# AFM forward pass: spare rows of five extra units go to DRAM and back by SP transfers

### What does this kernel compute?

```python
embeds = emb_table[jnp.arange(F)[None, :], sx]                 # 512 x 26 x 64, gathered
bi = embeds[:, i1, :] * embeds[:, i2, :]                       # 512 x 325 x 64
a = jax.nn.relu(jnp.einsum('bpd,da->bpa', bi, att_w_W) + att_w_b)
scores = jnp.einsum('bpa,ao->bpo', a, att_d_W) + att_d_b
w = jax.nn.softmax(scores, axis=1)
att_out = jnp.sum(w * bi, axis=1)
x = jnp.concatenate([att_out, dx], axis=-1)                    # 512 x 77
x = (x - mu) * jax.lax.rsqrt(var + EPS) * bn_gamma + bn_beta   # mu, var over the batch
x = jax.nn.relu(x @ w1 + b1)                                   # 256, then 128, then 64
...
out = jax.nn.sigmoid(x @ wf + bf)
```

### What does the change do?

The spare rows of the last five extra units are stored from `emb` to a DRAM tensor, `extra_rows`, and loaded into `emb` as rows of the extra unit, both by SP. These units are then turned like any other. The turning back, the copies `stage`, `rows_again`, `left_factor` and `spread_columns` are gone for them, and `spread_extra` stays for the first five main units. DVE zeroes the five units' rows of `emb` at the start. SP's program has the transfers between those of the diagonal. The turns have other places. The main units whose rows are stored for the five are, with the extra units that divide them into groups: 4 and 6-9; 10 and 12-14; 15-16 and 18-20; 21-22 and 24-25; 26-28 and 30.

```diff
+KEPT = tuple(tuple(g for g in (tuple(v for v in MAIN_AT[NEEDS[n - 1] + (n > 1):NEEDS[n] + 1] if a < v < b)
+                               for a, b in zip((-1,) + EXTRA_AT, EXTRA_AT)) if g) for n in range(1, len(EXTRA_AT)))
...
+        extra_rows = nc.dram_tensor("extra_rows", (NS, C, KM * SPARE, H * D), F32, kind="Internal").ap()
...
-        TURN_AT = {1: (0, "T"), 2: (0, "U"), 3: (1, "A"), 4: (1, "U"), 5: (1, "C"), 6: (2, "T"), 7: (2, "C"), 9: (3, "C"),
-                   11: (4, "E"), 12: (4, "E"), 13: (5, "P"), 15: (6, "B"), 17: (7, "P"), 21: (9, "P"), 22: (10, "S")}
+        TURN_AT = {1: (0, "T"), 2: (0, "U"), 3: (1, "A"), 4: (1, "U"), 5: (1, "C"), 6: (2, "P"), 7: (2, "B"), 8: (3,
+                   "S"), 9: (3, "C"), 10: (4, "U"), 11: (4, "P"), 12: (5, "S"), 13: (5, "P"), 15: (6, "B"), 17: (7,
+                   "C"), 21: (9, "P"), 22: (9, "E"), 28: (13, "S"), 29: (13, "S")}
         for v in range(8, NU):
             TURN_AT.setdefault(v, (v // 2 - 1, "T"))
-        UNTURN_AT = {5: (1, "B"), 11: (4, "P"), 17: (7, "T"), 23: (10, "S"), 29: (13, "T"), 31: (15, "S")}
-        STAGE_AT = {5: (1, "P"), 11: (3, "E"), 17: (6, "U"), 23: (9, "U"), 29: (12, "B"), 31: (14, "P")}
-        LATE_EXP = (3, 9, 14)
+        UNTURN_AT, STAGE_AT = (1, 'B'), (1, 'P')
+        LATE_EXP = (3, 14)
...
-            for b in range(LAST - 1):
+            def diagonal(b):
                 sp.wait_ge(compact_ready, b + 1)
...
                 for c in range(C):
                     diag_piece(sp.dma_start, b, c, diag_ready)
+            def bring_rows(n):
+                s, x = divmod(n, UE)
+                for group in KEPT[n - 1]:
+                    v0, v1 = group[0], group[-1] + 1
+                    k = 2 * MAIN_AT.index(v0) - s * KM
+                    sp.wait_ge(gathered[MAIN_AT.index(v1 - 1)], 2 * H * 16)
+                    for v in group[:-1]:
+                        sp.wait_ge(gathered[MAIN_AT.index(v)], 2 * H * 16)
+                    for c in range(C):
+                        sp.dma_start(extra_rows[s, c, k * SPARE:(k + 2 * len(group)) * SPARE, :].rearrange(
+                                         "(k q) d -> q k d", q=SPARE),
+                                     emb[Q * c + F:Q * (c + 1), 2 * v0:2 * v1, :, :].rearrange(
+                                         "q k h d -> q k (h d)")).then_inc(extra_kept, 16)
+                sp.wait_ge(pads_made, len(EXTRA_AT) - 1)
+                sp.wait_ge(extra_kept, 16 * C * sum(len(g) for g in KEPT[:n]))
+                v = EXTRA_AT[n]
+                for c in range(C):
+                    sp.dma_start(emb[Q * c:Q * c + F, 2 * v:2 * v + 2, :, :].rearrange("f k h d -> f k (h d)"),
+                                 extra_rows[s, c, 2 * x * F:2 * (x + 1) * F, :].rearrange(
+                                     "(k f) d -> f k d", f=F)).then_inc(extra_loaded[n - 1], 16)
+            diagonal(0)
+            bring_rows(1)
+            bring_rows(2)
+            diagonal(1)
+            bring_rows(3)
+            diagonal(2)
+            bring_rows(4)
+            diagonal(3)
+            bring_rows(5)
...
             def turn(v):
-                if v in EXTRA_AT:
-                    pe.wait_ge(rows_back, EXTRA_AT.index(v) + 1)
+                if v == EXTRA_AT[0]:
+                    pe.wait_ge(rows_back, 1)
+                elif v in EXTRA_AT:
+                    pe.wait_ge(extra_loaded[EXTRA_AT.index(v) - 1], 16 * C)
                 else:
                     pe.wait_ge(gathered[MAIN_AT.index(v)], 2 * H * 16)
...
+            for v in EXTRA_AT[1:]:
+                nc.vector.memset(emb[:, 2 * v:2 * v + 2, :, :], 0.0).then_inc(pads_made, 1)
```

More of the change, by code:

```diff
@@ L45 @@
 MAIN_AT = tuple(v for v in range(NU) if v not in EXTRA_AT)
-LEFT, DIRECT = EXTRA_AT[2:4], EXTRA_AT[4:]
-COLUMNS = LEFT + DIRECT
-TURNED = tuple(v for v in range(NU) if v not in COLUMNS)
 NEEDS = tuple(s * UM + ((x + 1) * 2 * F - 1) // (2 * SPARE) for s in range(NS) for x in range(UE))
+KEPT = tuple(tuple(g for g in (tuple(v for v in MAIN_AT[NEEDS[n - 1] + (n > 1):NEEDS[n] + 1] if a < v < b)
+                               for a, b in zip((-1,) + EXTRA_AT, EXTRA_AT)) if g) for n in range(1, len(EXTRA_AT)))
 BLOCKS = ((0, 6), (6, 12), (12, 18), (18, 24), (24, 28), (28, 32))
@@ L125, in afm_kernel @@
         emb = sb("emb", [128, 2 * NU, H, D])
-        extra_t = sb("extra_t", [128, NS, C, KM * SPARE])
+        extra_t = sb("extra_t", [128, C, 2 * (NEEDS[0] + 1) * SPARE])
         extra_stage = sb("extra_stage", [128, 2, C, Q])
@@ L175, in afm_kernel @@
         rows_back = sem("rows_back")
-        columns_ready = sem("columns_ready")
-        left_ready = sem("left_ready")
+        pads_made = sem("pads_made")
+        extra_kept = sem("extra_kept")
+        extra_loaded = [sem(f"extra_loaded{n}") for n in range(1, len(EXTRA_AT))]
         turned = sem("turned")
@@ L334, in turn @@
             def turn(v):
-                if v in EXTRA_AT:
-                    pe.wait_ge(rows_back, EXTRA_AT.index(v) + 1)
+                if v == EXTRA_AT[0]:
+                    pe.wait_ge(rows_back, 1)
+                elif v in EXTRA_AT:
+                    pe.wait_ge(extra_loaded[EXTRA_AT.index(v) - 1], 16 * C)
                 else:
                     pe.wait_ge(gathered[MAIN_AT.index(v)], 2 * H * 16)
-                if v - 2 in DIRECT:
-                    pe.wait_ge(rows_back, EXTRA_AT.index(v - 2) + 1)
-                elif v >= 2:
+                if v >= 2:
                     pe.wait_ge(prod_ready, (v - 1) * 2)
@@ L350, in unturn @@
             def unturn(v):
-                pe.wait_ge(staged, EXTRA_AT.index(v) + 1)
+                pe.wait_ge(staged, 1)
                 pe.wait_ge(prod_ready, (v - 1) * 2)
@@ L392, in pool_batch @@
                 pe.wait_ge(diag_ready, (b + 1) * 16 * C)
-                if 2 * q + 1 in COLUMNS:
-                    pe.wait_ge(rows_back, EXTRA_AT.index(2 * q + 1) + 1)
                 if q == 10:
@@ L397, in pool_batch @@
                 elif q == 12:
-                    pe.wait_ge(rows_back, len(EXTRA_AT))
+                    pe.wait_ge(prod_ready, NU * 2)
                 elif q > 0:
@@ L431, in at_place @@
             def at_place(p, place):
-                for v in at(UNTURN_AT, p, place):
-                    unturn(v)
+                if UNTURN_AT == (p, place):
+                    unturn(EXTRA_AT[0])
                 for v in at(TURN_AT, p, place):
-                    if v in TURNED:
-                        turn(v)
+                    turn(v)
                 for q in POOL_AT.get((p, place), ()):
@@ L493, in spread @@
             def spread(v):
-                act.wait_ge(turned, TURNED.index(v) + 1)
+                act.wait_ge(turned, v + 1)
                 src = tr_ps[v % 2][:, 0:X * Q].rearrange("p (x j) -> p x j", j=Q)
@@ L500, in spread_extra, with stage @@
             def spread_extra(v):
-                s, k = divmod(2 * MAIN_AT.index(v), KM)
+                k = 2 * MAIN_AT.index(v)
                 src = tr_ps[v % 2][:, 0:X * Q].rearrange("p (k c j) -> p k c j", c=C, j=Q)[:, :, :, F:Q]
-                dst = extra_t[:, s, :, k * SPARE:(k + 2) * SPARE].rearrange("p c (k q) -> p k c q", q=SPARE)
+                dst = extra_t[:, :, k * SPARE:(k + 2) * SPARE].rearrange("p c (k q) -> p k c q", q=SPARE)
                 nc.scalar.copy(dst, src).then_inc(extra_ready, 1)
[L507 to L527, removed]
+            def stage():
+                act.wait_ge(extra_ready, NEEDS[0] + 1)
+                nc.scalar.copy(extra_stage[:, :, :, 0:F],
+                               extra_t[:, :, 0:2 * F].rearrange("p c (k j) -> p k c j", j=F)).then_inc(staged, 1)
             def rows_again(v):
-                act.wait_ge(unturned, EXTRA_AT.index(v) + 1)
+                act.wait_ge(unturned, 1)
                 nc.scalar.copy(emb[:, 2 * v:2 * v + 2, :, :].rearrange("p k h d -> p (k h d)"),
                                tr_ps[v % 2][:, 0:2 * 128]).then_inc(rows_back, 1)
[L534 to L538, removed]
             def relu(u, r):
@@ L556, in at_place @@
             def at_place(p, place):
-                for v in at(UNTURN_AT, p, place):
-                    rows_again(v)
+                if UNTURN_AT == (p, place):
+                    rows_again(EXTRA_AT[0])
                 for v in at(TURN_AT, p, place):
[L560 to L564, removed]
+                    spread(v)
+                    if v in MAIN_AT[:NEEDS[0] + 1]:
                         spread_extra(v)
[L566 to L569, removed]
+                if STAGE_AT == (p, place):
+                    stage()
             nc.scalar.preload_act_table(ACT.Exp)
@@ L689, in _ @@
             nc.vector.memset(att_skew[:, :, :], 0.0).then_inc(zeros_made, 1)
+            for v in EXTRA_AT[1:]:
+                nc.vector.memset(emb[:, 2 * v:2 * v + 2, :, :], 0.0).then_inc(pads_made, 1)
             def products(v):
[L692 to L698, removed]
```

(8 more changed lines are left out.)

### What does the profiler show before the change?

How to read it: one execution, slowest core, us unless ns; L and a number is a source line. 1 busy time by engine, 2 the same in 40 slices (tenths; PEclk the granted TensorE clock), 3 DMA queues, 4 the chain that set the end, 5 groups by cost and what they waited for, 6 DMA issues and landing times.

```text
span 180.3 us, 4515 instructions
## 1 busy us (share of the span) xinstructions
PE 170.6 (95%) x1868; PEld 78.5 (44%) x1868; DVE 139.2 (77%) x181; ACT 126.6 (70%) x228; POOL 99.2 (55%) x113
## 2 busy tenths in 40 slices
PE   6998399999999999999999999999999999999985
PEld 6993123332333323334343434343435343549961
DVE  6232936767879798789989899978899999959751
ACT  8714366968697877978687888777986688564244
POOL 3777777777777777777777777777740000000000
PEclk9999789999999999999999999999999999999999
DMA  0321110111111421111511111501111300000000
GB/s 19 76 36 25 29 28 23 35 25 26 32 26 32 68 41 33 22 29 31 81 33 22 29 28 32 86 24 28 33 22 22 40 4 2 0 4 0 7 0 0
DMA packets 15612, 5.10 MB, mean 28 GB/s; under 512 B 13580, under 2 KB 13915, under 8 KB 15592
## 3 DMA queue, kind: packets, MB, share of 16 engines
q0 software_dynamic: 3328, 3.41, 9.1%
q1 hardware_dynamic: 12264, 1.40, 5.6%
HBM read 3.77 MB, written 0.00 MB: 21 GB/s over the span
## 4 chain that ended last, share of the span: by engine, by line
PE 87%; DVE 5%; ACT 5%; issue 1%; POOL 0%; DVEq 0%; POOLq 0%; ACTq 0%
PE z_ps L369 42%; PE s_ps L383 22%; PE g_ps L407 6%; PE z_ps L429 5%; PE tr_ps L346 4%; ACT hid L545 3%; DVE prod L711 3%; PE tr_ps L429 2%; PE z_ps L474 1%; PE tr_ps L354 1%; PE tr_ps L407 1%; PE z_ps L423 1%; PE z_ps L488 1%; DVE pooled_i L778 1%; DVE pooled L784 1%
## 5 line engine op out<-in xcount | busy, mean ns | idle before, releaser
L327 POOL DMA_INDIRECT emb<-in_L_rec_emb_table,rows_all x100 | 94.4, 944 | 30.5 <-issue 30.5
L545 ACT ACTIVATE hid<-z_ps,att_bias 128x872 f32<-128x872 f32 (+1 forms) x96 | 90.8, 990 | 29.0 <-PE z_ps L369 28.8
L711 DVE TENSOR_TENSOR prod<-tr_ps,emb_t 128x2496 f32<-128x2496 f32 x30 | 82.7, 2756 | 24.8 <-ACT extra_t L505 12.6
L369 PE MATMUL z_ps<-prod,att_w 64*64 64x436 f32 (+1 forms) x768 | 83.9, 548 | 2.8 <-DVE prod L713 1.9
L383 PE MATMUL s_ps<-hid,att_d_slide 128*32 128x325 f32 x512 | 41.7, 443 | 0.2
L369 PEld LDWEIGHTS z_ps<-prod,att_w 64*64 64x64 f32 x768 | 24.0, 133 | 40.1 <-issue 23.7
L383 PEld LDWEIGHTS s_ps<-hid,att_d_slide 128*32 128x32 f32 x512 | 13.5, 109 | 28.5 <-issue 18.3
L497 ACT COPY emb_t<-tr_ps 128x208 f32<-128x208 f32 x28 | 9.5, 338 | 10.6 <-PE tr_ps L346 10.6
L429 PE MATMUL z_ps<-ident 128*128 128x128 f32 x84 | 12.3, 319 | 1.7 <-POOL ident L315 1.7
L346 PE MATMUL tr_ps<-ident,emb 128*128 128x128 f32 x56 | 11.1, 292 | 2.2 <-DMA emb<-in_L_rec_emb_table,rows_all 2.2
L429 PEld LDWEIGHTS z_ps<-ident 128*128 128x128 f32 x84 | 12.1, 234 | 1.7 <-POOL ident L315 1.7
(11 more groups left out here) (91 smaller groups left out, 87.3 us busy)
## 6 DMA issues: line engine op xcount, KB each, us to landing
emb<-in_L_rec_emb_table,rows_all POOLq DMA_INDIRECT x100, 2.4
att_diag<-att_compact SPq DMA_DIRECT2D x16, 63.4 KB
w_sb<-in_L_rec_w SPq DMA_DIRECT2D x1, 128.0 KB
w_sb<-in_L_rec_w SPq DMA_DIRECT2D x1, 77.0 KB
emb<-in_L_rec_emb_table,rows_first POOLq DMA_INDIRECT x4
sx_in<-in_r_sx SPq DMA_DIRECT2D x1, 52.0 KB, 1.8
b_sb<-in_L_rec_b SPq DMA_DIRECT2D x3, 0.5 KB
att_w<-in_L_rec_att_w_W SPq DMA_DIRECT2D x2, 16.0 KB, 2.2
```

The costliest lines, as they stand in the source:

```text
L327: nc.gpsimd.indirect_dma_start(emb[:, 2 * v + kk, h, :], None, table.rearrange("f v d -> (f v) d"), bass.IndirectOffsetOnAxis(ap=rows[:, h ...
L369: mm = nc.tensor.matmul(z_ps[kk * A:(kk + 1) * A, 2 * (n % 2) + h, 0:width], att_w2[rows, :], cols[rows, kk, lo:lo + width], start=True, s ...
L545: nc.scalar.activation(hid[:, u % HID_RING, :, lo:lo + width], z_ps[:, 2 * (n % 2):2 * (n % 2) + 2, 0:width], ACT.Relu, bias=att_bias[:, : ...
L711: nc.vector.tensor_tensor(slot[:, :, 0:NFULL].rearrange("p x (s i) -> p x s i", i=F), left, right, ALU.mult).then_inc(prod_ready, 1)
```

### How long did it take before?

| | |
|---|---|
| three timed runs, us | 181.93, 182.09, 182.25 |
| profiled execution: own time, span of the trace, us | 182.13, 180.3 |
| busy share of the span | PE 95%, DVE 77%, ACT 70%, POOL 55% |
| chain that ended last, by engine | PE 87%, DVE 5%, ACT 5% |
| PE busy, 60 to 80 and 80 to 100 us | 20.00 and 20.00 us |
| granted PE clock, 15 to 25 us; 25 us to the end | 0.83; 1.00 |
| idle time before PE's hidden-layer matmuls (L369) | 2.8 us, of which 1.9 for DVE products |
| spare-row copies on ACT (L505) | 26 of 228 ns |

### What happened to the run time?

New time over old: 1.100, so slower.

The changed kernel takes 200.87 us, median of five runs (199.33 to 201.86), beside 182.25 us for the kernel before in the same measurement. The ratio is 1.100, with a 95% interval of 1.0954 to 1.1045: slower by 18.6 us. The forecast was 204.5 us, 197 to 210. The profiled execution took 201.28 us, its span is 199.5 us against 180.3 us, and its mean granted clock is 0.949 against 0.991.

A forecast was written before the change was run, and what follows sets the result against it. PE, busy without a gap mid-span, was taken to bound the kernel, each wait there adding to the time: 182.1 - 0.4 + 14.3 + 6.3 + 2.5 = 204.8, rounded to 204.5 us, 8 times in 10 between 197 and 210.

The forecast's parts named there:

- A wait of 14.3 us at unit 11's turn: PE at place P of pair 4, 58.15 us: rows there only at about 72.5 us, so PE stands still 14.3 us.
- The chain: SP from 58.6 us: diagonal issues 4.1 us, eight stores 3.6, landing 2.2, four loads 1.8, landing 2.2.
- No wait at units 17, 23 and 29: Their rows come in time, since SP's work for them ends well ahead of their turns.
- A wait of 6.3 us at unit 31: Last diagonal issued from 137.1 us, chain ends at 151.0 us, turn due at 144.7 us: PE waits 6.3 us.
- Slow matmuls after the waits, 2.5 us in all: Low granted clock after PE idles, 1.25 us lost in an earlier case; two long stalls may cost 2.5 us.
- Half a microsecond less for one pair of transposes: On PE, five turns back go for four added turns: one pair of transposes less, about 0.4 us.
- ACT's freed time worth nothing: Mid-span PE is busy without a gap, so ACT's idle time is worth nothing to the total.
- The copies as such: The change takes some ten microseconds of copies off ACT.
- The zeroing on DVE: Zeroing the rows falls into DVE's idle start; no term in the sum.
- The forecast's 22.4 us: Predicted slowdown: 204.5 us, rounded from 204.8, against a starting 182.1 us.

### Why was the prediction right?

The main cause is that the rows of unit 11, one of the five extra units now fetched by SP, stand in SP's program behind the first diagonal, and that diagonal's weights are ready at 58.5 us, about when PE comes to turn the unit. PE, which has work without a gap all through the middle of the span, stood still for 12.46 us. With only these transfers moved ahead of the first diagonal the kernel took 186.2 us instead of 200.9 us, against 182.5 us before the change; with the same done for unit 31 it took 181.8 us. The whole slowdown is thus the place of two groups of transfers in SP's program. Begun early, the way through DRAM costs nothing. Begun late, it is most of the wait: with SP waiting for the weights, then bringing unit 11's rows and only then issuing the diagonal, the wait was 7.96 us and the kernel took 197.2 us. The four issues of the diagonal are 3.7 us of the other 4.5 us. The new places of the turns cost nothing once the rows are early. With the rows late, the place of unit 11's turn may matter: before the change PE turned its rows for the products only at 61.59 us, 3.4 us behind the turning back at 58.15 us, and at that place it would have had some 3 us less to wait (an estimate from these two times). That was not run.

Point by point:

- A wait of 14.3 us at unit 11's turn was predicted: 12.46 us came. The chain was as drawn: diagonal issues, stores, landing, loads, landing. The size was too large by 1.8 us. From one store or load to the next SP took 0.39 us instead of 0.45 us, since one of these was priced by an unlike small transfer; the diagonal's issues took 3.70 us instead of 4.1 us; and each landing was counted from the end of a group of issues, though the last issue overlaps it. Landings measured from the start of the last issue were 2.72 us for the stores and 1.73 us for the loads, where 2.2 us had been taken for both.
- No wait at units 17, 23 and 29: right, PE waited for `extra_rows` twice only.
- A wait of 6.3 us at unit 31: 3.35 us came, the largest miss in proportion. The chain took 11.5 us from the last diagonal's first issue instead of 13.9 us, again from the issues of stores and loads, and from a landing of the stores of only 1.31 us. The turn was due 0.55 us later than reckoned, mostly because the 144.7 us that the forecast took for it are those of unit 30's turn, which stands right ahead of it. Where a wait is the difference of two long times, an error of 2 us in one of them halves it.
- Slow matmuls after the waits, 2.5 us in all: 3.8 us in the profiled execution, 2.2 us behind the first and 1.6 us behind the second. The size varies: a second profiled execution of the same kernel lost 1.55 us behind the first and 1.6 us behind the second. With PE kept busy through the first wait by 50 spare matmuls, the clock behind it was 1.00 instead of 0.50 and the first group took 1.69 us instead of 3.17 us. The Trainium skill, on its page "TensorE: Matmul & The Clock Gate", section "What's actually happening", has just the two levels 1.2 and 2.4 GHz, by what the engine did before. The trace agrees: the granted clock is 0.50 and 1.00, and 3.17 us is close to twice 1.69 us.
- Half a microsecond less for one pair of transposes, ACT's freed time worth nothing: with both groups of transfers moved, the change was worth 0.7 us (0.1 to 1.3), while ACT's busy time fell by 5.3 us. (The copies as such add up to 9.8 us less in the changed kernel, as forecast, but many overlap other instructions of ACT, and busy time counts such a stretch once.) That leaves room for the transposes and a few short waits for ACT, no more. The forecast had it as 0.4 us.
- The zeroing on DVE took 1.37 us in DVE's idle start; its first product began at 11.84 us, as before (11.82 us).

Sum: 12.46 + 3.35 + 2.2 + 1.6 - 0.4 = 19.2 us, which is the difference of the two spans (199.5 - 180.3); the 0.4 us in it is the forecast's own term, which no run measured alone. The forecast's 22.4 us was 20% over the measured 18.6 us, because the waits were too large by 1.8 and 3.0 us; that the clock's cost was too small by 1.3 us made up a part of it, which is luck.

The price of a landing has a place in the Trainium skill as well: the page "DMA: Bandwidth & Descriptors", section "Anatomy of one DMA — SWDGE (gpsimd) path", puts a fixed cost of about 2.0 us on a transfer that GpSimd issues and says that the wait for the written memory's receipt, most of that cost, is heaviest for DRAM. Here, where SP issues the transfers, the loads into SBUF took 1.73 and 1.92 us and the stores to DRAM 2.72 us at the first place and 1.31 us at the second: the mean is near, but the stores were not always the heavier ones. In all six profiled executions in which unit 31's rows were brought behind the last diagonal, the stores there took 1.30 or 1.31 us and the loads 1.72 to 2.71 us.

### What carries over to other kernels?

An engine that only issues transfers has an order too: a transfer whose data is long ready waits for whatever its program has ahead of it. When a dependency is moved from compute engines to a transfer queue, write down when the queue's program can reach it, add the issues and landings behind that, and compare with when the consumer comes; here exchanging two lines twice was worth 19 us. And issue two-leg transfers as soon as their source has landed, since on a path without gaps the legs, here 8 us together, are hidden only by starting early.

### What did the runs show of the hardware?

- The cost of the clock behind a wait of PE is not the same each time. Behind unit 31's wait the first group of 16 matmuls took 1.69 us after 3.45 us of waiting (the run with only unit 11's rows moved), 2.29 us after 3.35 us (the changed kernel) and 3.15 us after 3.40 us (the run with 50 matmuls); in the three other executions profiled, after 3.74, 3.75 and 3.88 us, it took 3.17, 3.17 and 3.06 us. Behind the long waits, 12.46, 11.88 and 7.96 us, the clock was at its lower level in the three executions profiled.
- A store's landing, from the start of its last issue, took 1.30 or 1.31 us at unit 31, when the gathers had ended, and 2.23 to 2.72 us at unit 11 beside the gathers. The diagonal's issues ahead made no clear difference there: 2.23, 2.27 and 2.72 us with them, 2.23 us without. The gathers' part in it was not isolated.
- SP took 0.81 to 1.92 us to issue one diagonal transfer of 63 KB in small pieces, mostly 0.83 us, and 0.26 to 0.56 us for a store, 1.60 us in one case.
